# Third layer's experts: chunks of 512 tokens in one block, gates multiplied in with the relu

**Profiler page.** The page is one execution under the profiler, slowest core; times in us unless marked ns, Lnnn a source line. Parts: engine busy times, 40 slices in busy tenths (PEclk is TensorE's granted clock), DMA queues, the critical chain, the costliest instruction groups (busy, mean ns, idle before and its releaser), DMA issues. The chain is left out here.

```text
span 4315.8 us, 78729 instructions
## 1 busy us (share of the span) xinstructions
PE 3521.4 (82%) x26908; PEld 2546.5 (59%) x26908; DVE 2596.1 (60%) x6282; ACT 2106.1 (49%) x5647; POOL 1741.8 (40%) x1927
## 2 busy tenths in 40 slices
PE   5888807655999979999996888885999999995581
PEld 2556603343666656666664888873777777774460
DVE  3666672442666646666664666663888888885233
ACT  4666704453556644444444444445666666661120
POOL 3554541312666653332320000002666666672406
PEclk7999958876999999999998999996999999997795
DMA  3777720012000000000001000001222222223122
GB/s 110 205 197 188 187 93 0 9 26 53 1 1 1 1 11 1 1 2 2 2 1 40 0 0 0 0 0 44 77 76 73 73 77 75 77 77 108 59 69 62
DMA packets 232672, 224.58 MB, mean 52 GB/s; under 512 B 59209, under 2 KB 176905, under 8 KB 232074
## 3 DMA queue, kind: packets, MB, share of 16 engines
q1 hardware_dynamic: 225642, 206.52, 16.8%
q0 software_dynamic: 4096, 8.40, 0.6%
q10 hardware_dynamic: 2592, 5.26, 0.3%
HBM read 166.10 MB, written 54.00 MB: 51 GB/s over the span
## 5 line engine op out<-in xcount | busy, mean ns | idle before, releaser
L2211 DVE TENSOR_TENSOR_SCAN a_h<-a_dA,a_dBu_psum 128x512 f32<-128x512 f32 x512 | 596.0, 1205 | 165.2 <-issue 104.4
L1216 POOL TENSOR_SCALAR a_probs<-a_probs,a_row_inv 128x128 f32<-128x128 f32 (+1 forms) x512 | 381.3, 762 | 278.3 <-DVE a_row_inv L1202 278.3
L2168 POOL TENSOR_TENSOR a_h<-a_h,main_g 128x512 f32<-128x512 f32 x256 | 383.5, 1500 | 270.6 <-DVE a_h L2211 260.6
L1714 DVE SCALAR_TENSOR_TENSOR m_acc<-m_o_psum,m_gate,m_acc 128x128 f32<-128x128 f32 x992 | 297.9, 347 | 116.3 <-PE m_o_psum L1678 115.9
L1935 PE MATMUL a_dBu_psum<-a_B_diag,a_dt_u_turned 64*128 64x128 f32 x4096 | 316.9, 289 | 20.6 <-DVE a_h L2211 19.8
L1678 PEld LDWEIGHTS m_o_psum<-m_values,m_hidden 128*128 128x128 f32 x2048 | 313.4, 197 | 30.0 <-ACT m_hidden L1696 2.6
L1670 PE MATMUL m_h_psum<-m_x,m_keys 128*128 128x256 f32 x1024 | 327.4, 410 | 0.0
L1696 ACT ACTIVATE m_hidden<-m_h_psum 128x256 f32<-128x256 f32 x512 | 196.6, 384 | 264.0 <-PE m_h_psum L1670 264.0
L190 POOL TENSOR_TENSOR main_g<-main_g,main_s 128x512 f32<-128x512 f32 x28 | 43.9, 1599 | 696.5 <-ACT main_g L173 696.5
L1541 POOL TENSOR_TENSOR r_position_q<-r_turned_q 128x512 f32<-128x512 f32 x128 | 160.0, 1272 | 388.8 <-DVE r_turned_q L1586 388.8
L1678 PE MATMUL m_o_psum<-m_values,m_hidden 128*128 128x128 f32 x2048 | 313.9, 279 | 0.0
(11 more groups left out here) (540 smaller groups left out, 8148.3 us busy)
## 6 DMA issues: line engine op xcount, KB each, us to landing
main_g<-a_b_c_rows SPq DMA_DIRECT2D x256, 256.0 KB, 3.1
a_band_rows<-main_g SPq DMA_DIRECT2D x64, 512.0 KB, 3.4
a_B<-a_band_rows SPq DMA_DIRECT2D x192, 128.0 KB, 3.2
a_A<-a_band_rows SPq DMA_DIRECT2D x192, 128.0 KB, 3.0
f_x_rows<-f_zero ACTq DMA_DIRECT2D x16, 320.0 KB, 8.8
f_x_expert<-f_x_rows SPq DMA_DIRECT2D x16, 320.0 KB, 2.8
f_y_rows<-f_y_expert SPq DMA_DIRECT2D x16, 320.0 KB, 2.2
f0b_stage_w<-L_ffn_up_weights SPq DMA_DIRECT2D x9, 512.0 KB, 4.3
```

Of the source, the lines that this page charges most:

```text
L1216: ins = nc.gpsimd.tensor_scalar(pr[:, h % NPR, tile[t]], pr[:, h % NPR, tile[t]], rinv[:, p % NST, q:q + 1], None, ALU.mult)
L1714: ins = nc.vector.scalar_tensor_tensor(out=acc[:, t, :], in0=o, scalar=gate[:, t, e:e + 1], in1=acc[:, t, :], op0=ALU.mult, op1=ALU.add)
L2168: tt(h[:, r, :, :], h[:, r, :, :], Cs[:, g % NCS, :, :], ALU.mult).then_inc(hc_pool, 1)
L2211: nc.vector.tensor_tensor_scan(flat, dA[:, M % NDA, q, k, :, :].rearrange("p n t -> p (n t)"), db[:, 2 * (g % 2) + k, :], 0.0, ALU.mult, A ...
```

**Old kernel.**

| what | us |
|---|---|
| time before, median of 3 runs | 4332.54 (4325.3 to 4337.08) |
| the profiled execution's own time | 4317.83 |
| its span | 4315.8 |
| TensorE busy in the span | 3521.4 (82%) |
| VectorE busy in the span | 2596.1 (60%) |
| DMA in the span, mean | 52 GB/s |
| VectorE, gate times output plus sum (L1714), 992 instructions | 297.9 |
| TensorE, `h` matmuls (L1670) | 327.4 |
| TensorE, `o` matmuls (L1678) | 313.9 |
| ScalarE, relu (L1696) | 196.6 |

**Computes.**

```python
x2 = _layernorm(src, ln2_g, ln2_b)
sel = jax.nn.sigmoid(x2 @ sel_w)
scores, idx = jax.lax.top_k(sel, K)            # K = 4 of E = 32
gate = (jax.nn.one_hot(idx, E, dtype=sel.dtype) * scores[..., None]).sum(-2)
h = jax.nn.relu(jnp.einsum('bsd,edh->bseh', x2, keys))
moe_out = jnp.einsum('bseh,ehd,bse->bsd', h, values, gate)
return src + moe_out
```

**Modification.** The 16 batches with their barriers become eight chunks of 512 tokens in one block. The choice of experts takes its marks from `match_replace` and a comparison. The gates of a chunk are transposed, written to DRAM as 32 rows of tokens, and read back with each row spread over all 128 partitions, four experts (1 MB) per transfer, into a ring of three buffers. VectorE takes the relu and the product with the spread gates in one instruction, out of PSUM; ScalarE has no more part in that. The values are then the weights of the second matmul, its outputs lie with the features on the partitions, and the 32 experts of a chunk add up in one PSUM bank. Scores and gates of the next chunk are worked out during the present one. The weights are loaded within the normalization ahead. Two helpers that nothing calls are removed.

```diff
@@ gate_and_norm: a new argument ahead=()
@@ -255,6 +255,8 @@
             def _(sp):
                 for dst, src in loads:
                     sp.dma_start(dst, src, allow_slow_non_contiguous=True).then_inc(landed, 16)
+                for dst, src in ahead:
+                    sp.dma_start(dst, src, allow_slow_non_contiguous=True).then_inc(ahead_in, 16)
                 if out is not None:
                     for k in range(N):
                         sp.wait_ge(x_new, k + 1)
@@ -262,34 +264,9 @@
                     sp.wait_ge(stored, 16 * N)
                 if loads:
                     sp.wait_ge(landed, 16 * len(loads))
+                if ahead:
+                    sp.wait_ge(ahead_in, 16 * len(ahead))
         q.barrier()
...
-def relu_experts(nc, c, d, src, x2, out):
-
-    E, TOPK = 32, 4
+def relu_experts(nc, c, d, weights, src, x2, out):
+
+    E, TOPK, W = 32, 4, BANK
+    NCH, NT = x2.shape[1] // W, W // P
+
+    GE, NG, NH, NP = 4, 3, 4, 3
+    PER = E // GE
+    keys, vals, selw = weights
     with Scope(nc, "m2") as s:
-        keys, vals = s.sb("keys", [P, E, P]), s.sb("values", [P, E, P])
-        selw = s.sb("sel_w", [P, E])
-        load(nc, s, [(keys[:], d["keys"].rearrange("e p n -> p e n")), (vals[:], d["values"].rearrange("e p n -> p e n")),
-                     (selw[:], d["sel_w"])])
-        iota = make_iota(nc, s, E)
-        tile_x = s.sb("x", [P, T])
-        sel, chosen, gate = s.sb("scores", [P, 2, E]), s.sb("chosen", [P, 2, E]), s.sb("gate", [P, 2, E])
-        m8, idx, idf = s.sb("top8", [P, 2, 8]), s.sb("idx", [P, 2, 8], U32), s.sb("idx_f", [P, 2, 8])
-        NH = 4
-        hs = s.sb("hidden", [P, NH, T])
-        acc = s.sb("acc", [P, 2, P])
-        hp = s.banks("h", 3)
-        op = s.banks("o", 3)
-        sp_ = s.banks("scores", 1)
-        fin = s.banks("final", 1)
-        copied, sel_mm, scored, step, gated, h_mm, h_act, o_mm, added, acc_mm = s.sems(
-            "copied sel_mm scored step gated h_mm h_act o_mm added acc_mm")
-        with nc.Fori(0, x2.shape[1] // T) as b:
-            with nc.Block() as block:
-                @block.tensor
-                def _(pe):
-                    pe.wait_ge(copied, 1)
-                    for t in range(2):
-                        nc.tensor.matmul(sp_[:, 0, t * E:(t + 1) * E], tile_x[:, t * P:(t + 1) * P], selw[:], start=True,
-                                         stop=True).then_inc(sel_mm, 1)
-                    for e in range(E + 2):
-                        if e < E:
-                            if e >= 3:
-                                pe.wait_ge(h_act, e - 2)
-                            nc.tensor.matmul(hp[:, e % 3, 0:T], keys[:, e, :], tile_x[:], start=True,
-                                             stop=True).then_inc(h_mm, 1)
-                        if e >= 2:
-                            f = e - 2
-                            pe.wait_ge(h_act, f + 1)
-                            if f >= 3:
-                                pe.wait_ge(added, 2 * (f - 2))
-                            for t in range(2):
-                                ins = nc.tensor.matmul(op[:, f % 3, t * P:(t + 1) * P], hs[:, f % NH, t * P:(t + 1) * P],
-                                                       vals[:, f, :], start=True, stop=True)
-                            ins.then_inc(o_mm, 1)
-                    pe.wait_ge(added, 2 * E)
-                    for t in range(2):
-                        ins = nc.tensor.transpose(fin[:, 0, t * P:(t + 1) * P], acc[:, t, :], c["ident"][:])
-                    ins.then_inc(acc_mm, 1)
-
-                @block.scalar
-                def _(act):
-                    nc.scalar.activation(tile_x[:], x2[:, tokens(b)], ACT.Copy).then_inc(copied, 1)
-                    act.wait_ge(sel_mm, 2)
-                    nc.scalar.activation(sel[:].rearrange("p t e -> p (t e)"), sp_[:, 0, 0:2 * E],
+        gate_rows = nc.dram_tensor("m2_gate_rows", (E, x2.shape[1]), F32).ap()
+        spread = s.sb("gate_spread", [P, NG, GE, W])
+        sel, rest, gate = (s.sb(n, [P, 2, NT, E]) for n in ("scores", "not_chosen", "gate"))
+        m8 = s.sb("top", [P, 2, NT, 8])
+        gate_t = s.sb("gate_T", [P, 2, P])
+        hs = s.sb("hidden", [P, NH, W])
+        hp = s.banks("h", NP)
+        ob = s.banks("o", 2)
+        sc = s.banks("scores", 1)
+        tb = s.banks("gate_T", 1)
+        (sel_mm, scored, topped, top_cut, replaced, marked, gated, gate_mm, gate_kept, rows_out, h_mm, h_gated, o_mm, added,
+         *spread_in) = s.sems("sel_mm scored topped top_cut replaced marked gated gate_mm gate_kept rows_out h_mm h_gated o_mm "
+                              "added spread_in0 spread_in1 spread_in2")
+
+        def cols(k):
+            return slice(k * W, (k + 1) * W)
+        with nc.Block() as block:
+            @block.tensor
+            def _(pe):
+                mm = nc.tensor.matmul
+
+                def score(k):
+                    if k:
+                        pe.wait_ge(scored, k)
+                    for t in range(NT):
+                        n = k * W + t * P
+                        ins = mm(sc[:, 0, t * E:(t + 1) * E], x2[:, n:n + P], selw[:], start=True, stop=True,
+                                 skip_group_check=True)
+                    ins.then_inc(sel_mm, 1)
+
+                def turn_gate(k):
+                    pe.wait_ge(gated, k + 1)
+                    if k:
+                        pe.wait_ge(gate_kept, k)
+                    nc.tensor.transpose(tb[:, 0, 0:P], gate[:, k % 2, :, :].rearrange("p t e -> p (t e)"),
+                                        c["ident"][:]).then_inc(gate_mm, 1)
+
+                def hidden(k, e):
+                    n = k * E + e
+                    if n >= NP:
+                        pe.wait_ge(h_gated, n - NP + 1)
+                    mm(hp[:, n % NP, :], keys[:, e, :], x2[:, cols(k)], start=True, stop=True).then_inc(h_mm, 1)
+
+                def value(n):
+                    k, e = n // E, n % E
+                    pe.wait_ge(h_gated, n + 1)
+                    if e == 0 and k >= 2:
+                        pe.wait_ge(added, k - 1)
+                    mm(ob[:, k % 2, :], vals[:, e, :], hs[:, n % NH, :], start=e == 0, stop=e == E - 1).then_inc(o_mm, 1)
+
+                score(0)
+                turn_gate(0)
+                for n in range(NCH * E + 2):
+                    k, e = n // E, n % E
+                    if n < NCH * E:
+                        hidden(k, e)
+                    if n >= 2:
+                        value(n - 2)
+                    if k + 1 < NCH and e == 4:
+                        score(k + 1)
+                    if k + 1 < NCH and e == 14:
+                        turn_gate(k + 1)
+
+            @block.scalar
+            def _(act):
+                for k in range(NCH):
+                    act.wait_ge(sel_mm, k + 1)
+                    if k >= 2:
+                        act.wait_ge(gated, k - 1)
+                    nc.scalar.activation(sel[:, k % 2, :, :].rearrange("p t e -> p (t e)"), sc[:, 0, 0:NT * E],
                                          ACT.Sigmoid).then_inc(scored, 1)
-                    for e in range(E):
-                        act.wait_ge(h_mm, e + 1)
-                        if e >= NH:
-                            act.wait_ge(o_mm, e - NH + 1)
-                        nc.scalar.activation(hs[:, e % NH, :], hp[:, e % 3, 0:T], ACT.Relu).then_inc(h_act, 1)
-
-                @block.vector
-                def _(dve):
-                    link = Link(dve, step)
-                    dve.wait_ge(scored, 1)
-                    for t in range(2):
-                        top_experts(nc, link, m8[:, t, :], idx[:, t, :], idf[:, t, :], iota[:], chosen[:, t, :],
-                                    sel[:, t, :], TOPK)
-                    link(nc.vector.tensor_tensor(gate[:], chosen[:], sel[:], ALU.mult))
-                    for e in range(E):
-                        dve.wait_ge(o_mm, e + 1)
-                        for t in range(2):
-                            o = op[:, e % 3, t * P:(t + 1) * P]
-                            if e == 0:
-                                ins = nc.vector.tensor_scalar(acc[:, t, :], o, gate[:, t, e:e + 1], None, ALU.mult)
-                            else:
-                                dve.wait_ge(added, 2 * (e - 1) + t + 1)
-                                ins = nc.vector.scalar_tensor_tensor(out=acc[:, t, :], in0=o, scalar=gate[:, t, e:e + 1],
-                                                                     in1=acc[:, t, :], op0=ALU.mult, op1=ALU.add)
-                            ins.then_inc(added, 1)
-                    dve.wait_ge(acc_mm, 1)
-                    nc.vector.tensor_tensor(out[:, tokens(b)], src[:, tokens(b)], fin[:, 0, 0:T], ALU.add)
-            s.barrier()
+                    act.wait_ge(gate_mm, k + 1)
+                    if k >= 2:
+                        act.wait_ge(rows_out, 64 * (k - 1))
```

(172 more changed lines are left out.)

**Outcome.** Faster: a run takes 2.9% less time than it did.

The kernel takes 4203.28 us (median of 4 runs, 4199.25 to 4205.57) where the kernel before took 4328.92 us beside it: a ratio of 0.9713 with a 95% interval of 0.9696 to 0.9731, that is 125.6 us less.

What follows compares the result with a forecast made beforehand. TensorE was to stay the bound: 440 us of experts and some 18 of one start, with 121 us of starts and most of a 17 us load removed, took 588 us to about 466, the kernel to 4211 us, between 4188 and 4245.

Steps and rivals of the forecast that it cites:

- TensorE's pace: Steady part of the experts: 512 tokens cost 1.72 us per expert, twice 0.88 or slightly less; 256 experts 440 us.
- 16 starts and ends: Between old batches: barrier, scores, choice and the end, 7.6 us per batch, 121 us in all, would be removed.
- a remainder: Each old batch: 35.7 us, of which 32 experts make 28; the other 7.6 us were barrier, scores, choice and end.
- The one start: Head of the stage: scores, choice, transpose, way through DRAM and first spread stand once, some 18 us, partly low clock.
- The load: Weight load ahead of the experts: 17 us with engines idle, most of it removed by hiding behind the normalization.
- 0.7 us per expert: VectorE in the steady part: about 0.7 us of each expert's 1.72, by the copy of 512 columns from PSUM.
- The choice: Choice of experts for the next chunk: 3 us, an estimate, fits into the lead of two experts.
- The spread of the gates over the partitions: Gate transfers: 1 MB wanted per four experts, 6.9 us; 1 MB had landed in 5.4 us; three buffers cover latency.
- The way to the other side: Spread as bound: 12.4 us per 1 MB, 64 need 794 us, kernel about 4540 us; chance of slower 0.03.

**Why the prediction was right.**

The main cause of the gain is that TensorE no longer stops and restarts between batches. With the old way of computing an expert kept whole, but all 16 batches in one block and the next batch's scores and choice made during the present one, the kernel took 4216.6 us instead of 4327.7: 111 of the 125 us. The stage, from the end of the normalization to the next layer's gate, shrank by 108.6 us in it: TensorE's idle time by 65.7 us, and its busy time on the same 3168 matmul records by 42.9, as the granted clock rose from 0.91 to 0.98. Hiding the weight load behind the normalization is the rest: with that load put back in front of a barrier, the stretch from the normalization's first matmul to the next layer grew by 15.4 us.

Point by point:

- TensorE's pace sets the stage. The forecast took 0.88 us per expert and 256 tokens from the timeline of before and expected 1.72 us for 512. It measured 1.71 to 1.72, at the full clock. The granted clock of the stage went from 0.91 to 0.98, and is 1.00 where the engine never waits. The Trainium skill, in "TensorE: Matmul & The Clock Gate", section "Loop structure matters more than you think", says that matmuls stay at the high clock where they follow each other and the transfers overlap with them, and that a long wait for a transfer ahead of them lets it drop. The trace agrees with the first; the waits between the old batches were for other engines.
- 16 starts and ends were put at 7.6 us each, 121 us in all, and taken as removed. Taking them out of the old form brought 108.6 us. The forecast called the 7.6 us barrier, scores, choice and the end, and left out the low clock: between two batches TensorE waits 0.84 us for the last sum and 3.40 us for the next tokens, and then works at 1.2 GHz for three us or more. With the starts gone its busy time fell by 42.9 us, 2.7 per batch; the granted clock of 0.93 over the 571 us of the batches accounts for 2.5 of these (an estimate, 0.07 of 571 us over 16). They were in the forecast's total, as part of a remainder, but not in its account of it.
- What is left of starts was seen in part. The one start was put at 18 us and measured 17.6, from the scores to the first value matmul. The work on later chunks, scores and a transpose of the gates, was not counted: chunks follow each other every 55.9 us, where 32 experts of 1.716 us make 54.9, so it takes 1.0 us of TensorE per chunk, 7 us for seven.
- The load was put at 17 us, mostly hidden. It is wholly hidden and brought 15.4 us, as the normalization was 1.6 us slower in that kernel.
- VectorE was put at 0.7 us per expert, and 0.69 was measured. The choice was put at 3 us and took 2.0, from 2355.53 to 2357.55 us in the kernel after; neither is ever waited for after the start.
- The spread of the gates over the partitions was a step that was mis-sized. A transfer of 1 MB was taken at 5.4 us, by another of the same size; the spread landed in 8.2 us (median), more than the 6.9 us that four experts take. It still cost nothing once the stage ran, as three buffers let transfers overlap: with 61 of the 64 transfers left out the stage took 466.4 us against 466.0. The way to the other side, 12.4 us per MB, did not come about.
- That the stage took just the 466 us of the forecast is partly luck. The terms named for it are 440 us of experts and 18 of the start, which make 458; nothing was named for the other 8. Measured are 18.4 us from the end of the normalization to the first value matmul, 446.1 to the end of the last and 1.5 to the next layer, so the unnamed 8 us stood in for the 7 us of scores and gate transposes and the 1.5 at the end. By the same bounds the old stage was 591.4 us and not 588, and the fall 125.4 us and not 122. The kernel's 4211 us was 8 too high: 4 by this fall and 4 as the kernel before took 4328.9 us beside it and not 4332.5.

What the forecast did not say, and what the runs show, is that the new inner form isn't needed for the gain. With the load in front of a barrier in both, the old form in one block and the new form in one block take 507.1 and 507.2 us from the normalization's first matmul to the next layer. From the first value matmul to the end of the last the new form is 12.9 us shorter, 446.2 against 459.1: 9 us by its pace (256 experts of 1.717 instead of twice 0.876 us), and 4 as scores and transposes take 1.0 us per chunk of 512 tokens instead of 0.7 per batch of 256. It loses that at the start, 17.9 us instead of 3.5 from scores to first value matmul, mainly because its gates go through DRAM before the first product. And with a barrier behind each chunk the new form took 4320.4 us, 7 us less than the kernel before, though it has half as many starts and the load hidden.

**What to carry to other kernels.**

When an engine is full in the steady part of a loop, compare the length of an iteration with the steady pace times its count: here 35.7 us against 28, which makes 121 us for 16 iterations, and working ahead in the old form brought 108.6 of them. Work ahead for the next iteration within one block before changing how an iteration computes; a rewrite that moves the work of engines that were waiting anyway (here 194 of ScalarE's 199 us, and 156 of VectorE's 351) changes the profile, but need not change the time. And a longer way into the first iteration is cheap only if it is walked once: some 18 us, 14 more than the old start, are bearable at the head of the stage, and eat the gain when a barrier repeats them.

**What the runs showed of the hardware.**

The normalization ahead of the experts began at a lower clock in the three kernels that load the weights beside it, but the load isn't shown to be the cause. In the timeline view its first centering matmuls, four records of 512 columns, took 3.46 us in the kernel after:

```profile
2300.78 3.46 PE L238 MATMUL norm_centered_psum<-main_g,main_center 128*128 128x512 f32 x4 [1.30 <-PEq L52]
```

In the old form in one block, where the load comes later, they took 1.96 us after the same pause of 1.30 us:

```profile
2298.82 1.96 PE L238 MATMUL norm_centered_psum<-main_g,main_center 128*128 128x512 f32 x4 [1.30 <-PEq L52]
```

It is so in all six traces: 3.29 to 3.46 us in the three kernels with the load beside it, 1.96 us in the three without. That is most of the 1.6 us told above. But in those three the clock had dropped once before any weight was asked for. This is the windows view of the kernel after, first ahead of the load, whose first transfer is issued at 2300.74 us, then between the drops, then in the first matmuls of the normalization:

```profile
2294.50:2297.50 3.00, 3.00 (x29) 1.21 (x21) 0.30 (x1) 0.00 (x1) 0.00 (x0) 0.50 0.00 0
2298.00:2300.70 2.70, 0.87 (x3) 0.30 (x2) 0.85 (x2) 0.00 (x0) 0.00 (x0) 1.00 0.00 0
2301.50:2304.00 2.50, 2.50 (x4) 0.95 (x3) 0.00 (x0) 0.60 (x1) 0.00 (x0) 0.50 0.42 91
```

And of the new form with the load behind the normalization, over the like stretch of the attention ahead:

```profile
2294.50:2297.50 3.00, 2.71 (x37) 1.54 (x38) 0.69 (x1) 0.22 (x2) 0.00 (x0) 1.00 0.00 0
```

The same 32 records of the attention took 3.45 us there and 2.02 us here. A load that isn't issued yet can't have caused the first drop, so the three kernels may differ from the others in something else that moves the clock; which, and whether the load has a part in the second drop, stays open.

The queue of the spreads has little to spare. Three transfers of 1 MB, issued within 1 us, each landed 9.5, 16.2 and 21.8 us after its issue in the kernel that has only these three, so one MB took some 6 to 7 us behind another, and the stage asks for one every 6.9. The kernel after moves 149 GB/s with the DMA engines busy for 0.73 of the time. A faster pace of the matmuls would probably turn the spread into the bound; that wasn't tried.

A 512-column float32 record of TensorE follows the next at 0.43 us at the full clock. By the Trainium skill, "TensorE: Matmul & The Clock Gate", section "Wait — 56ns, not 53.3ns?", a matmul of 512 columns follows the next after 215.7 ns; a float32 record takes twice that here, and each float32 matmul has two.
